# Cross-attention and FFN block: first projections wait per weight block, PSUM banks by least recent use, next x's moments later

### What does this kernel compute?

```python
# x, ctx: (8, 128, 512) float32; H = 16 heads, dk = 8, M = 4
def proj(x, W, bias):
    y = (x @ W.T + bias).reshape(b, s, H, dk, M)
    return jnp.transpose(y, (0, 2, 1, 3, 4))
def interfere(x):
    return x + 0.1 * amp[0] * jnp.einsum('bhsdi,hij->bhsdj', x, interference)
qh, kh, vh = (interfere(proj(q, Wq, bq)), interfere(proj(k, Wk, bk)), interfere(proj(v, Wv, bv)))
scores = jnp.einsum('bhqdm,bhkdm->bhqkm', qh, kh) / math.sqrt(dk)
weights = jax.nn.softmax(scores, axis=3)
out = jnp.einsum('bhqkm,bhkdm->bhqdm', weights, vh)
attn = out.transpose(...).reshape(b, s, dm) @ Wo.T + bo
# q = layernorm(x), k = v = ctx
x = x + attn
x = x + FFN(layernorm(x))        # silu(x Wg) * (x Wu), then Wd; D_FF = 1376
```

### What does the change do?

Three things change. The first projections of K, Q and V wait, ahead of the matmuls of block i, for the low part of block i alone, in place of all four blocks ahead of the first matmul. A prologue job gets, among the banks open to it, the one whose last job lies furthest back in the order (in step -2 this gives the same banks as before; in step -1 it gives 2, 3, 4, ... in turn). And "norm" of x 1 moves from ahead of Q's projection to behind Q's stack, with "xn" of x 1 (the normalisation by those moments) going behind the second block of Wv.

```diff
@@ plan()
-                ("split_ctx", 1), ("norm", 1), ("proj", QW, 0), *W(VW)[:1], ("stack", QW, 0), ("stack_load", QW, 0)):
+                ("split_ctx", 1), ("proj", QW, 0), *W(VW)[:1], ("stack", QW, 0), ("stack_load", QW, 0), ("norm", 1)):
         place(-2, *job)
-    for job in (("xn", 1), *W(VW)[1:2], ("bias", VW), *W(VW)[2:3], ("xT", 1), ("xin", 1), *W(VW)[3:], ("cin", 1),
+    for job in (*W(VW)[1:2], ("xn", 1), ("bias", VW), *W(VW)[2:3], ("xT", 1), ("xin", 1), *W(VW)[3:], ("cin", 1),
                 ("biasT",), ("proj", KW, 1), ("Wo",), ("bias_dot",)):
@@ build()
-        if n < alone:
-            BANK[j] = n % 8
-        elif j[0] == "bias_dot":
+        if j[0] == "bias_dot":
             BANK[j] = 3
         elif n < before:
-            BANK[j] = 2 + n % 6
+            free = range(0 if n < alone else 2, 8)
+            BANK[j] = min(free, key=lambda k: max((i for i in range(n) if BANK[banked[i]] == k), default=k - 8))
@@ tensor
-            def product(out_, lhs, rhs, n, part=None):
+            def product(out_, lhs, rhs, n, part=None, ready=None):
                 for i in range(n) if part is None else part:
+                    if ready is not None:
+                        ended(pe, *ready, i)
                     for k, (l, r) in enumerate(((0, 0), (0, 1), (1, 0))):
                         last = pe.matmul(...)
@@ projection()
-                if b == 0:
-                    ended(pe, "W", w, KB - 1)
...
-                return product(ps, lambda p, i: X[p][:, i, :], lambda p, i: (WH, WL)[p][w][:, i, :], KB, part)
+                return product(ps, lambda p, i: X[p][:, i, :], lambda p, i: (WH, WL)[p][w][:, i, :], KB, part,
+                               ("W", w) if b == 0 else None)
```

### What did one profiled run look like?

The page is one execution under the profiler, slowest core; times in us unless marked ns, Lnnn a source line. Parts: engine busy times, 40 slices in busy tenths (PEclk is TensorE's granted clock), DMA queues, the critical chain, the costliest instruction groups (busy, mean ns, idle before and its releaser), DMA issues. The chain is left out here.

```text
span 420.1 us, 9125 instructions
## 1 busy us (share of the span) xinstructions
PE 406.5 (97%) x3612; PEld 317.8 (76%) x3612; DVE 259.5 (62%) x518; ACT 169.7 (40%) x374; POOL 56.8 (14%) x97
## 2 busy tenths in 40 slices
PE   8899999999999999998989999999999999999996
PEld 8786667777777777776767777788878888888875
DVE  3764778889899898879897567654422224122212
ACT  3532256656546465655765652442311111111110
POOL 2404212123122122212221000000000000000000
PEclk9999999999999999999999999999999999999999
DMA  9977785756767764777532352552200005000002
GB/s 227 370 230 252 238 272 176 232 180 205 251 203 221 241 215 109 243 243 240 156 105 86 97 172 79 152 175 56 91 11 0 2 0 200 2 0 0 2 0 100
DMA packets 61922, 61.25 MB, mean 146 GB/s; under 512 B 6600, under 2 KB 49608, under 8 KB 59816
## 3 DMA queue, kind: packets, MB, share of 16 engines
q1 hardware_dynamic: 58872, 60.11, 45.7%
q0 software_dynamic: 2048, 0.54, 0.6%
q10 hardware_dynamic: 960, 0.02, 0.1%
HBM read 41.11 MB, written 19.92 MB: 145 GB/s over the span
## 5 line engine op out<-in xcount | busy, mean ns | idle before, releaser
L622 ACT ACTIVATE PT<-PS 128x512 f32<-128x512 f32 x128 | 69.6, 595 | 69.4 <-PE PS L994 67.4
L789 DVE TENSOR_REDUCE mx<-PS 128x4 f32<-128x512 f32 x128 | 82.2, 684 | 16.4 <-PE PS L985 16.0
L579 POOL DMA_DIRECT2D Qst<-nmT x64 | 36.8, 579 | 147.4 <-ACT nmT L588 147.1
L985 PEld LDWEIGHTS PS<-Kst,Qst 24*128 24x128 f32 x512 | 33.3, 185 | 24.9 <-issue 18.8
L766 DVE SCALAR_TENSOR_TENSOR cin<-xin,PS 128x512 f32<-128x512 f32 (+1 forms) x22 | 15.1, 687 | 59.3 <-ACT xin L608 59.3
L985 PE MATMUL PS<-Kst,Qst 24*128 24x128 f32 x512 | 42.3, 283 | 1.7 <-DVE mx L789 1.0
L994 PE MATMUL PS<-Qst,Kst 26*128 26x128 f32 x512 | 42.3, 283 | 0.0
L608 ACT ACTIVATE xin<-PS 128x512 f32<-128x512 f32 (+1 forms) x22 | 13.1, 597 | 66.1 <-PE PS L917 64.0
L1017 PE MATMUL PS<-PT,Vpad 128*32 128x128 f32 x1024 | 37.9, 277 | 0.4 <-ACT reg L629 0.4
L917 PE MATMUL PS<-x2H,gH 128*128 128x512 f32 (+1 forms) x88 | 35.1, 399 | 1.5 <-DVE kq L774 1.1
L917 PE MATMUL PS<-x2H,uH 128*128 128x512 f32 (+1 forms) x88 | 34.9, 396 | 0.0
(11 more groups left out here) (125 smaller groups left out, 782.2 us busy)
## 6 DMA issues: line engine op xcount, KB each, us to landing
stack_scratch<-kqH SPq DMA_DIRECT2D x32, 256.0 KB, 2.9
Kst<-stack_scratch SPq DMA_DIRECT2D x8, 1024.0 KB, 5.2
Qst<-stack_scratch SPq DMA_DIRECT2D x8, 1024.0 KB, 5.2
stack_scratch<-kqL SPq DMA_DIRECT2D x16, 256.0 KB, 3.2
fin<-in_WgT_dram SPq DMA_DIRECT2D x10, 256.0 KB, 3.6
fin<-in_WuT_dram SPq DMA_DIRECT2D x10, 256.0 KB, 3.9
fin<-in_WdT_dram SPq DMA_DIRECT2D x10, 256.0 KB, 3.6
cin<-in_ctxT_dram SPq DMA_DIRECT2D x8, 256.0 KB, 5.1
```

The source lines that it names most:

```text
L579: pool.dma_start(Qst[slot(j[1])][RROWS + p:P:SLOT, u, :, :].bitcast(F32), nmT[q % 2][4 * M * p:4 * M * (p + 1), :].bitcast(F32)).then_inc( ...
L622: act.activation(PT[e % PTN][:, k, :, :], PS[:, 2 + k, :].rearrange("p (c t) -> p c t", c=4), ACT.Exp, scale=DK ** -0.5).then_inc(exp_read ...
L789: dve.tensor_reduce(mx[:, 2 * i + k, :], PS[:, k, :].rearrange("p (m t) -> p m t", m=M), AX.X, ALU.max, negate=True).then_inc(max_ready, 1)
L985: last = pe.matmul(PS[:, h, m * S:m * S + S], Q[SLOT * q:SLOT * q + RROWS, u, m, :], K[SLOT * q:SLOT * q + RROWS, u, m, :], start=True, st ...
```

### How fast was the old version?

| | |
|---|---|
| median of 3 runs | 421.79 us (421.15 to 422.35) |
| profiled execution: time, span | 421.92 us, 420.1 us |
| PE busy (matmul) | 406.5 us, 97% |
| DVE busy | 259.5 us, 62% |
| ACT busy | 169.7 us, 40% |
| PE busy in 26 to 33, 33 to 41, 41 to 60, 100 to 150 us | 6.56 of 7, 8.00 of 8, 17.63 of 19, 50.00 of 50 |
| DVE busy in 100 to 150 us | 45.05 of 50 |
| granted TensorE clock | 1.00 throughout |
| moments of one x: VectorE L756, L758, L760; GpSimd L551 | 0.69, 0.18, 0.15; 0.55 us |
| split of one block of Wv: ScalarE, VectorE | 0.60, 0.69 us |
| load of stacked Q from DRAM, issue to landing | 4.8 us |

### What was expected?

TensorE was taken to bound the kernel, so prologue savings would move everything behind forward: -1.4 us at Q's projection, -0.8 at the second Wv block, +1.1 waiting for normalised x, sum -1.1, giving 420.7 us, range 419.9 to 421.7.

### Faster or slower?

The kernel needs nearly the same time, 0.44% more.

The changed kernel takes 423.02 us (median of 13 executions, 421.54 to 427.57) against 421.32 us (13 executions beside them, 420.18 to 425.14): ratio 1.0044, 95% interval 1.0025 to 1.0062. It is slower by 0.4%, although TensorE gets through its prologue sooner.

A forecast was written before the change was run, and what follows sets the result against it.

The forecast's parts named there:

- The terms on TensorE: TensorE's prologue: -1.4 us at Q's projection, -0.8 at the second Wv block, +1.1 waiting for normalised x; sum -1.1 us.
- still slack: Load of stacked Q, landing at 35.4 us, comes no later than before; the bias product ends near 36.2 us.
- Moved moments: Rival in the experiments: the moved moments or the banks cost the time, by TensorE's 1.05 us wait for normalised x.
- The clock: Rival in the experiments: the changed kernel is slow because TensorE spends more of its executions at the lower clock level.
- Q's writes could collide with K's load: Prologue transfers: Q's load lands over 2 us later, then about 422.3 us; chance of slower 0.04.

### Why was the prediction wrong?

The forecast was a gain of 1.1 us (420.7 us, range 419.9 to 421.7); measured was a loss, 423.02 against 421.32 us.

**The terms on TensorE came out, on average.** The forecast took 1.4 us from Q's projection (it no longer waits for the last block of the mixed weights), 0.8 us from the second Wv block (its bank is free), and gave back 1.1 us, as TensorE would wait for the normalised x. In the changed kernel the 1.46 us of idle time ahead of Q's projection and the 0.80 us ahead of the Wv block are gone, and the wait for x is 1.05 us. From the start of K's projection to the start of the bias product, the last work ahead of the loop, TensorE took 21.54 and 21.53 us in two traces of the kernel before and 20.89 and 20.08 us in two of the changed one: 0.65 and 1.46 us less, against 1.1 us forecast. In the first of these, 0.84 us was lost again to a wait for Q's sum with its bias: VectorE took the low part of the next context first, whose load had just landed.

**The step that failed: "still slack" at the load of the stacked Q.** The forecast said that the load of stacked Q, which landed at 35.4 us while TensorE was busy until 37.4 us, would come no later than before, and so would stay hidden with the bias product ending near 36.2 us. Both halves were wrong.

First, moving the writes of Q's stack up against K's load made them land later. K and Q of the first sequence are written to DRAM and loaded back in stacked form, all by SyncE's queue, in the order K's load, Q's writes, Q's load. In the changed kernel its writes are issued 0.4 us behind the 1 MB load of the stacked K, in two traces, where before they came 2.1 and 2.8 us behind. The load of stacked Q waits for those writes. It went out 8.04 and 8.47 us behind K's load with the change, and 7.45 and 7.17 us behind it before. K's load took longer as well: 5.8 and 6.2 us, against 5.1 and 4.9 us. And it does not come sooner with the change (23.87 and 24.23 us, against 23.35 and 23.47 us). So what TensorE had saved only made its wait longer: the changed kernel's TensorE ended the bias product at 35.35 and 35.39 us and waited 1.59 and 2.36 us for stacked Q; without the change it did not wait. Where the writes follow K's load at once, the DMA engines moved 217 and 205 GB/s from 1 to 3 us behind the issue of that load; where it had a lead of 2 us or more, they moved 279 and 270 GB/s.

Second, the slack was read from one execution in which the first weights came late (K's projection at 12.24 us), which put TensorE late and let the load look early. In a second trace of the same kernel K's projection started at 11.35 us, and the slack was 0.7 us, not 2. A saving of 1.1 us cannot wholly pass through that, even with a load that comes no later.

**The main cause of the measured outcome** is therefore that the first scores are set by the chain load of K, writes of Q, load of Q, and no longer by TensorE, and that the change lengthened this chain by letting Q's writes run into K's load. In the two traces with the change Q's load went out 1.6 us later than in the two without it (means 32.3 and 30.7 us). About 0.9 us of that is the longer way from K's load to Q's load; the other 0.6 us is that K's load itself went out later, and the cause of that is open (see the end of this section).

What shows the part of the collision: with the whole change kept and only K's load moved behind Q's writes, Q's load went out at 29.05 us instead of 31.91 us, TensorE did not wait, and the kernel took 419.82 us, ratio to the kernel before 0.9972 (0.9950 to 0.9994). With the whole change kept and Q's writes merely held back by 1.75 us, Q's load came 7.25 us behind K's and K's load took 5.0 us, as before the change, and the kernel took 421.91 us (ratio 1.0009, 0.9987 to 1.0032). With the waits by block undone but banks and moments as changed it took 422.24 us (ratio 1.0004, 0.9985 to 1.0022).

From the first scores to the end of the span it is 382.6 to 383.6 us in seven of the eight traces; the eighth, with K's load behind, took 386.55 us with a fallen clock. So a shift of the first scores reaches the end, give or take the 1 us by which these executions differ. The traces do not give the size of the loss: the two of the changed kernel are quick executions of theirs (421.54 and 422.63 us), and their first scores come only 0.5 us later on average than in the two of the kernel before.

**The rivals.** Moved moments: their 1.05 us wait is there in the kernels that lose nothing and in the one that gains, so it does not explain the loss. The waits by block alone, put into the kernel before, gave 1.0015 (0.9988 to 1.0041): no gain, with a wait of 1.84 us ahead of the scores. Among executions with a mean granted clock of 0.998 or more they alone cost 1.4 us: 422.30 against 420.87 us (eight executions each, which do not overlap; the whole change lies at 422.64 us beside them). The clock: of 25 executions of the changed kernel 10 had a mean granted clock under 0.993, of 70 of the kernel before 4. Among executions at 0.998 or more the changed kernel still lies 1.5 us higher (422.64 us, 10 executions, against 421.18 us, 31 executions), about as much as the medians of all differ (1.7 and 1.25 us in the two comparisons), so the clock does not carry the typical loss. At that clock the kernel with Q's writes held (421.14 us, 7 executions) and the one with the waits by block undone (421.23 us, 5) lie where the kernel before does, and the one with K's load behind Q's writes lies below it (419.78 us, 7). Why the clock falls more often with the change stays open: neither of its two traces holds such a fall ahead of the last matmul. The long tail (up to 427.6 us) is made of such executions: the five above 425 us had a mean clock of 0.983 to 0.988.

**What the forecast named and priced too low.** It did say that Q's writes could collide with K's load, at 422.3 us and "slower by a hair at most", and gave a loss of over 0.3% a chance of 0.04. The trace of the kernel before had more to say: K's load, issued at 23.47 us, took 4.9 us, so that it was under way until 28.4 us. Q's writes, issued at 26.30 us, already ran into its end, and moved forward by 1.4 us they would fall into its middle. The Trainium skill, page "DMA: Bandwidth & Descriptors", section "Queues, rings and completion order", states that a transfer's semaphore increment lands only after every earlier write of the same DMA engine. By that rule writes issued behind a 1 MB load cannot be reported done before the load. The traces agree with it, though none tests it against another rule: in the changed kernel K's load landed at 29.7 us (23.87 + 5.8) and Q's load, which waits for the writes, went out at 31.91 us; with the writes ahead of K's load it went out at 29.05 us, while K's load was under way until 31.8 us (26.14 + 5.7). Nor can the writes overtake K's load in this kernel by being ready sooner: in the second trace of the changed kernel the high part of Q's stack was ready at 24.15 us, and its writes went out at 24.61 us, behind the issue of K's load in SyncE's queue (24.23 us).

**Open.** K's load was issued at 23.35 and 23.47 us in the two traces of the kernel before and at 23.87 to 24.31 us in the five others that have it in the same place. Its transfers ahead are the same ones. It is late with the waits by block alone (24.29 us) and also with everything but those (24.31 us), so no single part of the change explains it; whether it is chance can't be told from so few traces. It moves the first scores by up to about 1 us. Nor does it follow TensorE: K's writes were issued anywhere from 16.38 to 17.70 us, and K's load, which waits for them, went out 5.8 to 7.8 us later. The earliest writes (16.38 us) had a later load (23.87 us) than the latest ones (17.70 and 23.47 us).

### What carries over to other kernels?

When an engine on the critical path is made faster, look at each transfer that its work starts: an earlier start is only worth something if the transfer then lands earlier, and here writes issued close behind a 1 MB load did not. Put the transfer that something else waits for ahead of the large load that has time; here, with the rest of the change in place, that order turned a loss of 0.4% into a gain of 0.3%. And do not take slack from one execution: measure it in two, or from the execution in which the upstream work comes early.

### What did the runs show of the hardware?

Writes of 0.75 MB issued 0.4 us behind a 1 MB load were done 7.7 us after they were issued (24.24 to 31.91 us, by the load that waits for them); issued 1.65 us ahead of that load they were done after 4.6 us (24.49 to 29.05 us). The load took 5.8 to 6.2 us where the writes came 0.4 to 0.6 us behind it (three traces), 5.6 us where they came 1.1 us behind, and 4.9 to 5.1 us where they came 1.8 to 2.8 us behind (three traces). With the writes ahead of it the load took 5.7 us.

TensorE's granted clock can fall inside the loop of this kernel. In the second trace of the kernel before it fell from its upper level, 2.4 GHz, to 1.2 GHz (0.50 in 194 to 196 us) behind a stretch in which TensorE was less busy, and came back (in order after the span's stretch: busy PE, PEld, DVE, ACT and POOL, clock, DMA share, GB/s):

```profile
186.00:190.00 4.00, 3.96 (x67) 2.71 (x55) 3.38 (x6) 2.30 (x8) 1.12 (x2) 1.00 0.98 228
190.00:194.00 4.00, 2.97 (x61) 2.26 (x61) 3.62 (x10) 2.50 (x6) 1.52 (x3) 0.95 0.84 297
194.00:198.00 4.00, 4.00 (x38) 2.50 (x30) 2.85 (x7) 1.32 (x4) 0.17 (x1) 0.62 0.68 215
198.00:202.00 4.00, 4.00 (x59) 3.10 (x55) 3.10 (x8) 3.15 (x11) 1.18 (x2) 1.00 0.35 100
```

It fell at the same place in the changed kernel with K's load behind Q's writes (0.50 from 194 to 200 us), where TensorE had been busy for 2.93 of the 4 us ahead. But TensorE was as little busy in that stretch in traces whose clock stayed at 1.00: 2.99 of 4 us in the first trace of the kernel before, 2.93 of 4 in those of the changed kernel and of the one with Q's writes held. So that stretch alone does not decide it.

From the first scores to the end the execution with the short fall took 383.6 us and the one with the longer fall 386.55 us, against 382.6 to 383.5 us in the six traces without a fall. The longer fall cost about 3 us; what the short one cost is not shown.
